# A graph network on eight cores: two units in further PSUM banks, the last graph in halves, every engine's order rewritten

### What does this kernel compute?

```
h = maximum(layernorm(x), 0)                       # x: 32 graphs, 256 nodes, 128 channels
A = (adj != 0)
for l in range(5):                                 # five layers
    m   = h @ weight[l]
    agg = einsum('bij,bid->bjd', A, m)
    r = sigmoid(agg @ w_ih_r.T + b + h @ w_hh_r.T + b)
    z = sigmoid(agg @ w_ih_z.T + b + h @ w_hh_z.T + b)
    n = tanh(agg @ w_ih_n.T + b + r * (h @ w_hh_n.T + b))
    h = (1 - z) * n + z * h
x = x + h * mask
h = maximum(layernorm(x), 0)
d = (sum(adj, -1) + 1e-5) ** -0.5
return x + (d[:, None] * adj * d[None, :]) @ (h @ weight) + bias
```

### Which lines change?

Units 0 and 1 write their r and z gates to banks of their own (`r_bank`, `z_bank`), and units 0 to 2 gather into one bank. The first adjacency is loaded ahead of the third x. ScalarE takes the first norm of graph 1 as well, GpSimd edges and a first low part (`v_low` comes behind two roots there), and the first gathers come ahead of the gate products. In the tail the shift of the second norm goes from VectorE to GpSimd (VectorE makes the negated mean), graph 2's h2 is made in one ScalarE step from x2, and the last graph's steps are done for each half of its nodes: new h, turn, x2, statistics, `conv_g`, copy, `conv_y`, result. The seven filler matmuls (`keep_up`) become one, and `conv_g(0)` and `conv_y(0)` stand ahead of the last graph's turn. The lists of all engines are written anew; one store is issued by ScalarE. What is computed is the same.

```diff
+        r_bank, z_bank = [ps_in[1]] + [ps_r] * (UNITS - 1), [ps_z, ps_p[1]] + [ps_z] * (UNITS - 2)
+        p_bank = [ps_p[0]] * 3 + [ps_p[k % 2] for k in range(3, UNITS)]
...
-        end_t, end_g, end_y = [ps_t, ps_t, ps_in[0], ps_in[1]], ps_p * 2, [ps_hn, ps_r, ps_t, ps_z]
+        end_t, end_g, end_y = [ps_t, ps_t, ps_in[0]], [ps_p[0], ps_p[1], ps_p[0]], [ps_hn, ps_in[1], ps_t]
+        last_t, last_g, last_y = [ps_r, ps_z], [ps_p[1], ps_p[0]], [ps_z, ps_r]
...
-        BY_SCALAR = (2, 3)
+        BY_SCALAR = (1, 2, 3)
...
+            load_adj(0)
             load_x(2)
-            load_adj(0)
             sp.dma_start(wf[:], w_first).then_inc(in_first, 16)
+            load_x(3)
             load_adj(1)
-            load_x(3)
+            sp.dma_start(wm[:], w_rest).then_inc(in_rest, 16)
             load_adj(2)
-            sp.dma_start(wm[:], w_rest).then_inc(in_rest, 16)
+            load_adj_t(0)
             load_adj(3)
+            load_adj_t(1)
+            load_adj_t(3)
             sp.dma_start(wt[:], w_tail).then_inc(in_tail, 16)
-            load_adj_t(0)
-            load_adj_t(1)
...
 
-                pe.wait_ge(z_done, UNITS)
+                pe.wait_ge(rhn_done, UNITS)
                 for _ in range(count):
-                    nc.tensor.matmul(ps_z[:, 0:P], warm[:], warm[:], start=True, stop=True)
+                    nc.tensor.matmul(ps_hn[:, 0:P], warm[:], warm[:], start=True, stop=True)
...
-                if k >= 2:
+                if 1 <= k <= 2:
+                    pe.wait_ge(p_lo_done, k)
+                if k == 3:
+                    pe.wait_ge(z_done, 2)
+                if k >= 4:
                     pe.wait_ge(p_lo_done, k - 1)
                 for i in range(K):
-                    nc.tensor.matmul(ps_p[k % 2][:, 0:N], tile(n_hi[c], i), edge[c][:, i * N:(i + 1) * N],
+                    nc.tensor.matmul(p_bank[k][:, 0:N], tile(n_hi[c], i), edge[c][:, i * N:(i + 1) * N],
                                      start=(i == 0), stop=False)
...
-                if k:
-                    pe.wait_ge(z_done, k)
-                gate_h(ps_z, 1, k, False)
+                if k >= 2:
+                    pe.wait_ge(z_done, 1 if k == 2 else k)
+                gate_h(z_bank[k], 1, k, False)
 
...
+            def flip_last(t):
+
+                pe.wait_ge(h_done, UNITS + t)
+                pe.wait_ge((r_done, z_done)[t], UNITS)
+                nc.tensor.transpose(last_t[t][:, 0:P], tile(h[LAST], t), ident[:]).then_inc(hend_ready[LAST], 1)
...
+            def conv_g_last(t):
+                pe.wait_ge(in_adj_t[LAST], 16)
+                pe.wait_ge(h2_by_act[LAST], 1)
+                pe.wait_ge(end_by_dve[LAST], H2_TILE1)
+                pe.wait_ge(g_done[1 + t], 1)
+                for i in range(K):
+                    a = i * N + t * P
+                    last = nc.tensor.matmul(last_g[t][:, 0:P], tile(h2[LAST], i), adjts[LAST][:, a:a + P],
+                                            start=(i == 0), stop=(i == K - 1))
+                last.then_inc(last_g_ready[t], 1)
...
+            def conv_y_last(t):
+                pe.wait_ge(in_tail, 16)
+                pe.wait_ge((last_g_by_act, last_g_by_dve)[t], 1)
+                pe.wait_ge(end_by_dve[LAST], X2[LAST][1 - t])
+                nc.tensor.matmul(last_y[t][:, 0:P], tile(g[LAST], t), w_conv, start=True, stop=True).then_inc(
+                    last_y_ready[t], 1)
...
-            warm_up(12); flip(0); warm_up(4); z_h(0); r_h(0); warm_up(1); unite(0); gather_hi(0); gather_lo(0)
-            flip(1); hn(0); gather_hi(1); r_hi(0); r_lo(0); z_p(0); new_p(0); flip(2); gather_lo(1); r_h(1)
...
-            flip_end(1); r_h(19); r_hi(19); r_lo(19); hn(19); z_h(19); new_p(19); z_p(19); flip_end(2)
-            keep_up(7); flip_end(3); conv_g(0); conv_g(1); conv_y(0); conv_g(2); conv_y(1); conv_g(3); conv_y(2)
-            conv_y(3)
+            warm_up(12); flip(0); warm_up(5); gather_hi(0); gather_lo(0); unite(0); flip(1); hn(0); r_h(0)
+            z_h(0); r_hi(0); r_lo(0); z_h(1); flip(2); r_h(1); z_p(0); gather_hi(1); gather_lo(1); hn(1)
+            new_p(0); flip(3); r_hi(1); z_h(2); r_lo(1); new_p(1); z_p(1); gather_hi(2); gather_lo(2); r_h(2)
...
+            z_p(18); flip_end(1); r_h(19); r_hi(19); r_lo(19); z_h(19); hn(19); new_p(19); z_p(19); flip_end(2)
+            conv_g(0); keep_up(1); conv_y(0); flip_last(0); flip_last(1); conv_g(1); conv_g(2); conv_y(1)
+            conv_g_last(0); conv_g_last(1); conv_y(2); conv_y_last(1); conv_y_last(0)
...
-            v_high(); first_n_hi(0); t_high(0); u_high(0); p_high(0); first_n_hi(1); t_high(1); norm1(2)
...
-            reset_gate(19); update_gate(19); candidate(19); relu_h2(0); relu_h2(1); copy_g(0); scale_h2(2, K)
-            copy_g(1); scale_h2(3, 1); scale_y(0); copy_g(2); scale_y(1); copy_g(3)
+            first_n_hi(0); t_high(0); v_high(); norm1(1); p_high(0); u_high(0); t_high(1); first_n_hi(1)
...
+            reset_gate(19); relu_h2(0); update_gate(19); candidate(19); copy_g(0); relu_h2(1); relu_h2(2)
+            copy_g(1); scale_y(0); scale_last_h2(); copy_g(2); scale_y(1); copy_last_g()
+            store(1)
...
+            def last_new_part(t):
+                a = tile(ps_in[1], t)
+                dve.wait_ge(z_done, UNITS)
+                dve.wait_ge(n_done, UNITS)
+                nc.vector.scalar_tensor_tensor(a, tile(z_g[LAST], t), 1.0, a, ALU.subtract, ALU.mult).then_inc(zn_done, 1)
+
+            def last_new_h(t):
+                dve.wait_ge(zn_done, UNITS + t)
+                dve.wait_ge(zh_done, UNITS)
+                nc.vector.tensor_tensor(tile(h[LAST], t), tile(zh[LAST], t), tile(ps_in[1], t),
+                                        ALU.subtract).then_inc(h_done, 1)
+
...
-            def shift2_of(c):
-                dve.wait_ge(inv2d_done[c], 1)
-                nc.vector.scalar_tensor_tensor(shift2[c][:], mv2[c][:, 0, :], -1.0, inv2d[c][:], ALU.mult,
-                                               ALU.mult).then_inc(end_by_dve[c], 1)
...
+            def negate_mean2(c):
+                dve.wait_ge(end_by_dve[c], MOMENTS2[c])
+                nc.vector.tensor_scalar(minus_mean2[c][:], mv2[c][:, 0, :], -1.0, None, ALU.mult).then_inc(end_by_dve[c], 1)
...
+            def copy_last_g():
+                dve.wait_ge(last_g_ready[1], 1)
+                nc.vector.tensor_copy(tile(g[LAST], 1), last_g[1][:, 0:P]).then_inc(last_g_by_dve, 1)
...
-            stats1(0); moments1(0); add_eps(0); bias_rz(); norm1(0); stats1(1); moments1(1); stats1(2)
-            add_eps(1); t_low(0); moments1(2); first_n_lo(0); add_eps(2); edges(0); negate_mean(2); norm1(1)
...
-            new_h(18); reset_h(19); moments2(1); add_in(19); conv_x2(2); shift2_of(0); scale2(1); stats2(2)
-            new_part(19); moments2(2); new_h(19); scale2(2); shift2_of(1); center2(2); conv_x2(3); stats2(3)
-            moments2(3); scale2(3); center2(3); scale_h2(3, 1); result(2); result(3)
+            stats1(0); moments1(0); add_eps(0); norm1(0); stats1(1); moments1(1); bias_rz(); add_eps(1)
+            negate_mean(1); edges(0); first_n_lo(0); stats1(2); moments1(2); t_low(0); add_eps(2); stats1(3)
+            p_low(0); negate_mean(2); moments1(3); u_low(0); t_low(1); add_eps(3); negate_mean(3); first_n_lo(1)
...
+            stats2(1); new_h(18); reset_h(19); moments2(1); add_in(19); conv_x2(2); scale2(1); negate_mean2(1)
+            stats2(2); last_new_part(0); moments2(2); last_new_h(0); last_new_part(1); scale2(2)
+            negate_mean2(2); last_new_h(1); last_x2(0); last_stats2(0); last_x2(1); last_stats2(1); moments2(3)
+            scale2(3); center_last(); scale_last_h2(); copy_last_g(); result(2); last_result(1); last_result(0)
...
+            def edges(c):
+                pool.wait_ge(in_adj[c], 16)
+                nc.gpsimd.tensor_scalar(edge[c][:], adjs[c][:], 0.0, 0.0, ALU.is_equal,
+                                        ALU.is_equal).then_inc(edge_done[c], 1)
+
+            def first_n_lo(c):
+                pool.wait_ge(h0_by_act[c], 1)
+                pool.wait_ge(nhi_first[c], 1)
+                nc.gpsimd.tensor_tensor(n_lo[c][:], h0[c][:], n_hi[c][:].bitcast(F32), ALU.subtract).then_inc(nlo_first[c], 1)
+
+            def shift2_of(c):
+                pool.wait_ge(inv2d_done[c], 1)
+                pool.wait_ge(end_by_dve[c], MINUS_MEAN2[c])
+                nc.gpsimd.tensor_tensor(shift2[c][:], minus_mean2[c][:], inv2d[c][:], ALU.mult).then_inc(shift2_done[c], 1)
...
-            root1(0); v_low(); root1(1); join_h(0); root1(2); shift1_of(2); join_h(1); root1(3); shift1_of(3)
...
-            old_part(15); h_low(18); old_part(16); h_low(19); old_part(17); old_part(18); root2(0); add_bias(1)
-            add_bias(0); old_part(19); root2(1); add_bias(2); root2(2); add_bias(3); root2(3); result(0)
-            result(1)
+            root1(0); root1(1); shift1_of(1); v_low(); root1(2); shift1_of(2); join_h(0); root1(3); shift1_of(3)
```

(66 more changed lines are left out.)

214 lines of the change are left out of this document (111 added, 103 removed).

### What did one profiled run look like?

The page is one execution under the profiler, slowest core; times in us unless marked ns, Lnnn a source line. Parts: engine busy times, 40 slices in busy tenths (PEclk is TensorE's granted clock), DMA queues, the critical chain, the costliest instruction groups (busy, mean ns, idle before and its releaser), DMA issues.

```text
span 81.7 us, 1905 instructions; the slowest of 8 cores (80.8 to 81.7 us)
## 1 busy us (share of the span) xinstructions
PE 76.1 (93%) x578; PEld 72.6 (89%) x578; DVE 63.9 (78%) x200; ACT 57.9 (71%) x163; POOL 43.8 (54%) x68
## 2 busy tenths in 40 slices
PE   4998999999999999999999999999999999879950
PEld 4997779989989999999999899999999999758930
DVE  0468989999879897879859778786888999997050
ACT  6203089969699899877979895797798634668810
POOL 3081917772752938225563369275837218997420
PEclk9999999999999999999999999999999999999999
DMA  1949999500000000000000000000000000000042
GB/s 23 195 110 273 330 262 346 191 15 4 0 4 0 0 0 8 4 0 0 0 0 8 0 0 0 0 4 0 0 8 0 0 0 8 0 0 0 0 154 102
DMA packets 2889, 4.19 MB, mean 51 GB/s; under 512 B 320, under 2 KB 1600, under 8 KB 2880
## 3 DMA queue, kind: packets, MB, share of 16 engines
q1 hardware_dynamic: 2880, 4.07, 17.5%
HBM read 3.55 MB, written 0.52 MB: 50 GB/s over the span
## 4 chain that ended last, share of the span: by engine, by line
PE 70%; DVE 10%; DMA 8%; issue 4%; SPq 3%; ACT 2%; DVEq 0%
DMA wf<-w_first 8%; PE ps_p L223 5%; PE ps_p L233 5%; PE ps_t L210 5%; PE ps_p L323 5%; PE ps_t L191 3%; PE ps_r L252 2%; PE ps_r L262 2%; PE ps_z L267 2%; PE ps_in L267 2%; PE ps_r L253 2%; PE ps_z L263 2%; PE ps_r L263 2%; PE ps_z L262 2%; PE ps_r L251 2%
## 5 line engine op out<-in xcount | busy, mean ns | idle before, releaser
L686 POOL TENSOR_TENSOR zh<-z_g,h 128x256 f32<-128x256 f32 x20 | 14.9, 747 | 15.0 <-ACT z_g L417 15.0
L679 POOL TENSOR_TENSOR h_lo<-h,h_hi 128x256 fp32r<-128x256 f32 x16 | 11.8, 737 | 8.8 <-ACT h_hi L405 8.8
L417 ACT ACTIVATE z_g<-ps_z,b_rz 128x256 f32<-128x256 f32 x20 | 9.5, 475 | 3.1 <-PE ps_z L267 2.8
L557 DVE SCALAR_TENSOR_TENSOR ps_in<-z_g,ps_in 128x256 f32<-128x256 f32 x20 | 8.5, 423 | 2.9 <-ACT ps_in L422 2.6
L544 DVE SCALAR_TENSOR_TENSOR rhn<-ps_hn,wr,r_g 128x256 f32<-128x256 f32 x20 | 9.6, 481 | 1.5 <-ACT r_g L411 0.8
L411 ACT ACTIVATE r_g<-ps_r,b_rz 128x256 f32<-128x256 f32 x20 | 9.5, 473 | 1.7 <-PE ps_r L267 1.5
L422 ACT ACTIVATE ps_in<-ps_in,wr 128x256 f32<-128x256 f32 x20 | 9.0, 448 | 1.6 <-DVE ps_in L551 1.4
L551 DVE TENSOR_TENSOR ps_in<-ps_in,rhn 128x256 f32<-128x256 f32 x20 | 8.5, 427 | 0.9 <-PE ps_in L267 0.6
L233 PE MATMUL ps_p<-edge,n_lo 128*128 128x256 f32 x40 | 9.0, 307 | 0.0
L223 PE MATMUL ps_p<-edge,n_hi 128*128 128x256 f32 x40 | 8.8, 300 | 0.2 <-ACT n_hi L389 0.2
L563 DVE TENSOR_TENSOR h<-zh,ps_in 128x256 f32<-128x256 f32 x20 | 8.2, 411 | 0.2
(11 more groups left out here) (111 smaller groups left out, 255.1 us busy)
## 6 DMA issues: line engine op xcount, KB each, us to landing
adjs<-adj SPq DMA_DIRECT2D x4, 256.0 KB, 6.6
adjts<-adj_t SPq DMA_DIRECT2D x4, 256.0 KB, 8.3
xs<-x SPq DMA_DIRECT2D x4, 128.0 KB, 4.7
out<-y SPq DMA_DIRECT2D x4, 128.0 KB, 1.9
wf<-w_first SPq DMA_DIRECT2D x1, 256.0 KB, 6.4
wm<-w_rest SPq DMA_DIRECT2D x1, 256.0 KB, 7.2
wt<-w_tail SPq DMA_DIRECT2D x1, 196.0 KB, 7.9
wr<-w_recur SPq DMA_DIRECT2D x1, 195.0 KB, 2.5
```

The source lines that it names most:

```text
L417: nc.scalar.activation(z_g[graph(k)][:], ps_z[:, 0:N], ACT.Sigmoid, bias=b_rz[:, 1:2]).then_inc(z_done, 1)
L557: nc.vector.scalar_tensor_tensor(a, z_g[graph(k)][:], 1.0, a, ALU.subtract, ALU.mult).then_inc(zn_done, 1)
L679: nc.gpsimd.tensor_tensor(h_lo[c][:], h[c][:], h_hi[c][:].bitcast(F32), ALU.subtract).then_inc(h_lo_done, 1)
L686: nc.gpsimd.tensor_tensor(zh[c][:], z_g[c][:], h[c][:], ALU.mult).then_inc(zh_done, 1)
```

### How fast was the old version?

| what | before |
| --- | --- |
| time, median of 3 runs (range) | 83.18 us (83.12 to 83.57) |
| the profiled execution's own time / span of its slowest core | 83.48 us / 81.7 us |
| PE busy over the span | 76.1 us (93%) |
| DVE, ACT, POOL busy | 63.9, 57.9, 43.8 us |
| stretch 6 to 12 us: PE busy / DVE busy | 5.37 / 5.11 us |
| stretch 28 to 68 us: PE busy / DVE busy / ACT busy | 40.00 / 33.29 / 32.38 us |
| stretch 68 to 72 us: PE busy / DVE busy | 3.69 / 4.00 us |
| stretch 72 to 80 us: PE busy / DVE busy | 6.15 / 4.37 us |
| granted TensorE clock from 0 to 80 us | 1.00 |

### Did it help?

Run time went up by 1.0%.

The changed kernel takes 84.0 us (median of 8 runs, 83.7 to 84.59) against 83.16 us (82.94 to 83.75, 8 runs) of the kernel before run beside it: a ratio of 1.010, with a 95% interval of 1.008 to 1.013. It is slower by 1%. In some executions, whatever the kernel, a few cores take some per cent longer; ratios and core means go by the others alone, medians in us by all.

The account below looks back on a forecast made before the run. TensorE is full from 28 to 68 us, so only the ends can gain: 0.4 + 0.4 + 0.6 + 0.3 = 1.7 us, cut to 1.3 us for new in-order waits, giving 81.9 us, range 80.9 to 83.2 us.

Parts of the forecast that it names:

- The middle: From 28 to 68 us: TensorE busy 40.00 of 40.00 us, so new orders can't shorten it, only add a stall.
- this way: Rival: stalls of 0.1 us in each of 20 units of the full middle, 2 us, 83.9 us; slower 0.09.
- the two ends: Start and end of the kernel, the only places where time could be gained: 1.7 us summed.
- The start: Between 6 and 12 us: unit 0's gathers run ahead of the united weight's load, gaining 0.4 of 0.63 us idle.
- The last h: At 72.39 us: VectorE's 0.43 us shift ahead of it goes to GpSimd; with last graph's halves, 0.4 us.
- The wait of the last product: From last h2 (75.80 us) to its product (76.49 us): first graph's product replaces fillers; up to 0.69, counted 0.6 us.
- From product to result: From 76.49 to 79.37 us: product, copy, second product and result overlap in halves, gaining 0.3 us.
- The last store: At the kernel's end: its own time was to stay, with no gain counted.

### Why it came out slower

**The main cause.** The rewritten lists of the first layer leave TensorE waiting between 12 and 20 us, 0.6 to 0.7 us of its work, and the new end, 0.3 to 0.5 us shorter, doesn't pay for it. The new kernel takes 1.010 times the time of the kernel before (1.008 to 1.013). With only the end changed, and the lists up to 62 us those of before, the ratio is 0.997 (0.993 to 1.001); with the old lists up to 45 us it is 1.001 (0.997 to 1.004). So the loss, 1.3% or 1.1 us against the kernel with only the end changed (each of the two ratios is uncertain by 0.3 to 0.4%), comes from the first 45 us. The traces place most of it: as the mean of the eight cores TensorE has 67.0 matmuls from 12 to 20 us before, 66.1 with only the end changed, and 61.0 and 59.9 in two executions of the new kernel. At 0.12 us for a matmul that is 0.6 to 0.7 us against the kernel with only the end changed. From 20 to 68 us it is 397.6 in the new kernel and 396.3 in the other, so nothing is lost there. A marker near the end agrees: the last matmul of the last z gate starts at 69.34 us with only the end changed, and at 69.85 and 70.33 us in the two executions of the new kernel, 0.5 and 1.0 us later. With the old lists up to 22 and up to 30 us the stretch is back at 65.6 and 65.3 matmuls; their times, 1.007 and 1.009, don't show it, since each lost 4 to 5 matmuls, 0.5 us, where old and new lists meet. The remaining 0.4 us of the 1.1 us is placed only in part: in the second execution of the new kernel the stretch up to 12 us was short of 2.5 matmuls (0.3 us) against the kernel with only the end changed, in the first it wasn't. The united weight's matmuls started 0.7 us behind their load there, at 9.43 us as the mean of the cores, and 0.5 us behind it in the first; with only the end changed it was 0.2 us. The start of the first comparison, which waits for the first adjacency, varies by more than that over the cores (6.3 to 7.9 us in the first execution, 7.1 to 8.1 us in the second). No run separates the lists of the first layer from the banks of units 0 and 1 and the order of the loads, which changed with them: the kernels with the old lists have the old banks and loads as well.

**None of the steps put back is the cause by itself.** In the new kernel the largest gap (0.7 us on the slowest core, up to 18.25 us) ends when GpSimd has made the edges of graph 3, a comparison of 2.11 us that VectorE does in 0.43 us. With that comparison back on VectorE the kernel still took 1.011 times the time (1.002 to 1.020), with 60.9 matmuls in the stretch: TensorE then waited for `p_lo`, 0.2 us idle and 0.38 us lost, because VectorE is itself busy for 7.8 of the 8 us. With `v_low` put ahead as well, 1.006, and still 61 matmuls. With `p_lo` taken ahead too, 1.008, against 1.010 of the new kernel beside it: the wait moved to `u_lo`, 0.78 us. With TensorE and VectorE both full (8.00 and 7.83 of 8 us in the kernel before), each step that was put right made another one late, by 0.38 us and then by 0.78 us. The kernel before has an order there in which its slowest core's TensorE never waited. Which order of the new lists would do as well was not found.

**The middle.** The prediction said that from 28 to 68 us TensorE is full and that the new orders could only add stalls, at worst 0.1 us in each of 20 units for 83.9 us. That they could only add was right; in the middle they added nothing (334 matmuls in 40.00 us in both). The time of 83.9 us that it gave for this way is near the 84.0 us measured, yet the mechanism is another: a few large waits in the first layer, not a small one in every unit. It had looked for stalls in the full middle; for new waits anywhere it took 0.4 us off its sum, and it named none in the stretch from 12 to 20 us, where they cost 0.6 to 0.7 us. That is the step that failed first: the kernel before was as full there as in the middle (67 matmuls in 8.00 us), VectorE was at 7.83 us of it, and the change put a long step of another engine into it. The second step that failed is the size of the two ends, put at 1.7 us and worth 0.3 to 0.5 us, as the next paragraphs show: the new end on the lists of before took 0.3% off the time (the ratio of 0.997), not the 1.3 us forecast. The chance of 0.80 for faster was set by the two ends alone.

**The start.** The prediction counted 0.4 us for gathers done ahead of the united weight, in time in which TensorE waits for the weight's load. They brought nothing: the weight's matmuls start at 9.06 us as the mean of the cores against 9.13 us, though the load landed at 8.55 us against 9.02 us. The low gather, which now stands ahead of them, waits for `n_lo` and so holds them 0.5 us behind their load, where it was 0.1 us. And what the gathers had changed places with, the products of the old h for both gates (6 matmuls, 0.7 us), had filled the same idle time before. `n_lo` takes 1.23 us when GpSimd's `v_lo` runs beside it and 0.42 us when that has been moved away; with `v_low` ahead the weight's matmuls start 0.1 us behind their load again, but the norm of graph 0 takes 1.27 us instead of 0.60 us. The edges, which had met GpSimd's steps before (0.86 and 0.96 us instead of 0.43 us), are freed, and `n_lo` of graphs 2 and 3 meets them now (0.91 and 0.99 us instead of 0.41 us). The Trainium skill, page "SBUF — State Buffer", section "Who interferes with whom", has VectorE and GpSimd share a port pair under an exclusive lock, so that one engine can block the other for a whole instruction: among others a VectorE instruction with two SBUF inputs contends with a GpSimd instruction that reads SBUF, and one with at most one SBUF input, outside the two-port modes, does not. The trace agrees with that in `n_lo`, whose inputs `h` and `n_hi` both lie in SBUF, with 1.23 against 0.42 us, and in that VectorE's low parts with one input in PSUM keep their 0.40 to 0.43 us beside GpSimd. Running beside GpSimd is not enough by itself: in the kernel before, the `n_lo` of the first layer overlap a GpSimd instruction by 0.25 to 0.43 us on all cores and take 0.39 to 0.42 us. Whether the lock is what stretches them was not tested by itself.

**The last h, put at 0.4 us.** It brought nothing: 3.14 us after the last z-gate matmul starts, against 3.09 us. A shift of 0.43 us left VectorE, but a negated mean (0.16 us), a deviation's sum and graph 2's statistics stayed in its list ahead of the last half, and new h in halves with the moments between them takes longer than in one piece.

**The wait of the last product, put at 0.6 us.** Right in kind and near in size: from h2 to the product's start 0.69 us before and 0.25 us after, a gain of 0.44 us. The inverse deviation comes 0.43 us earlier as well, but h2 only 0.08 us, since VectorE's half of h2 takes 0.75 us beside GpSimd's `add_bias` where it took 0.29 us.

**From product to result, put at 0.3 us.** 2.88 us before and 2.74 us after, a gain of 0.14 us.

**The last store, taken as unchanged.** It grew: the end of the span comes 2.20 us after the last result before and 2.33 us after. Three stores are issued from results that end at 78.80, 79.13 and 79.64 us (78.12, 78.61 and 79.37 us before), and these are the times to landing, first of the kernel before, then of the new one:

```profile
DMA to landing us min/median/max: 1.9/1.9/1.9
```

```profile
DMA to landing us min/median/max: 1.7/2.1/2.3
```

That their results end closer together than before (within 0.84 us, against 1.25 us) goes with the longer landing; no run separates it from the other changes. So of the 1.7 us that the prediction added up the end gave 0.66 us to the last result and 0.5 us to the end of the span. In the second execution of the new kernel and with only the end changed the last result comes as early (9.41 and 9.40 us after the marker), but the span ends 2.55 us behind it, so that 0.3 us is left. Run with only the end changed this was worth 0.3%, with an interval that reaches no change.

### What carries over to other kernels?

Before moving work onto another engine in a stretch where the bottleneck engine is full, look up what that same step costs there (here 2.11 us against 0.43 us), and who waits for it, and check that the second-busiest engine has room: where both are full, taking one wait away brought up the next here. Count the instructions that the bottleneck engine gets through in equal windows before and after; the window in which the count falls is where the time went, even if the wait has no named releaser. When a change rewrites everything, put one part alone onto the old kernel (here the end, 0.997), rather than repair the new one step by step, and look at the join for a wait of its own before believing the time of such a hybrid.

### What did the runs show of the hardware?

- A comparison of 128x512 float32 to edges took 2.11 us on GpSimd and 0.43 us on VectorE.
- The kernel before and the one with only the end changed run the same instructions up to about 62 us. In their profiled executions the second took 0.3 us longer over 45 us, spread evenly (on core 0 it was 0.04 us behind at 14.6 us and 0.34 us at 58.6 us), at a granted clock of 1.00 in both. So absolute times of two traces are compared to no better than that, and counts over 48 us to no better than 3 matmuls (399.1 and 396.3 from 20 to 68 us).
- Three stores of 128 KB whose results ended within 0.84 us of each other took up to 2.3 us to land in the new kernel, and up to 2.6 us in its second execution and with only the end changed; the three of the kernel before, within 1.25 us, took 1.9 us each.
- VectorE made the low part of a 128x256 tile from two inputs in SBUF in 0.39 to 0.42 us, and in 0.86 to 1.23 us in some of the cases in which a GpSimd instruction ran beside it; with one input in PSUM it took 0.40 to 0.43 us beside GpSimd as well.
